# Row vectors turned on VectorE, squares summed by TensorE, and loads and passes spread more evenly in a kernel of layer norm, attention and a ternary feed-forward

## The edit

The tile `stat` holds a mean, 1/std, maximum and minimum of each row, one row of x a partition. Where these are needed along the free axis, they were written to DRAM element by element; now VectorE turns them in 32x32 blocks, and four stores of whole rows write them. The two squared halves are no longer added on VectorE: TensorE accumulates both in PSUM, and there are four buffers of squares. VectorE's steps in a macro tile are 12 instead of 8, with the plan, the maxima and the square roots (on ScalarE) at other steps. The range passes moved into the projections are those of rows 256 to 511 from macro tile 6 on, in place of rows 0 to 255 from macro tile 7 on. In the first attention pass a slot has 3 (later 2) units of x and 6 tiles of wf, and normalising comes after the slot's third tile. In macro tile 0, two transposes of macro tile 1 move into the V matmuls.

```diff
-    sq = [at(f"sq{i}", [128, 512], BF16, RG + 8 * KB + KB * i) for i in range(2)]
-    sqs = [at(f"sqs{i}", [128, 512], BF16, RG + 10 * KB + KB * i) for i in range(2)]
+    sq = [at(f"sq{i}", [128, 512], BF16, RG + 8 * KB + KB * i) for i in range(4)]
...
         if m == 2:
-            order = tm[:8] + [t for p in zip(fm, tm[8:]) for t in p] + fm[len(tm) - 8:]
+            order = tm[:8] + fm + tm[8:]
+        elif m == 3:
+            order = tm[:2] + [t for p in zip(fm, tm[2:6]) for t in p] + fm[4:] + tm[6:]
         else:
-            n = min(len(tm), 8)
-            order = [t for p in zip(fm, tm) for t in p] + tm[n:] + fm[n:]
+            order = [t for p in zip(fm, tm[:4]) for t in p] + fm[len(tm[:4]):] + tm[4:]
...
     def early_range(m, lc):
-        return m >= 7 and lc < 2
+        return m >= 6 and lc >= 2
...
+    late = [u for u in range(4 * NM) if not early_range(u // 4, u % 4)]
     for s in range(NS):
-        per = [("tm", s, g) for g in range(8) if not early_range(s, g // 2)]
-        for k in range(3 if s < 7 else 9):
-            if nwf < 64:
-                per.insert(2 * k + 1, ("wf", 0, nwf))
-                nwf += 1
+        n = 3 if s < WSLOT else 2
+        per = [("tm", u // 4, 2 * (u % 4) + h) for u in late[:n] for h in range(2)]
+        late = late[n:]
+        for k in range(min(6, 64 - nwf)):
+            per.insert(2 * k + 1, ("wf", 0, nwf))
+            nwf += 1
...
         for s in range(NS):
-            if s >= 1:
-                e.wait_ge(s_sr, MCN * s)
-            q_load(s + 1)
             for k, t in enumerate(tiles2[s]):
+                if k == 2:
+                    if s >= 1:
+                        e.wait_ge(s_sr, MCN * s)
+                    q_load(s + 1)
...
-                if k == 1:
+                if k == 5 or k == len(tiles2[s]) - 1 < 5:
                     for lc in range(4):
                         r = s * 512 + lc * 128
                         if s >= 1:
                             e.wait_ge(s_yst[lc], 16 * s)
...
-        def norm_sum(m, j):
-            e.wait_ge(s_sq, 8 * m + 2 * j + 2)
-            if 4 * m + j >= 2:
-                e.wait_ge(s_nm, 4 * m + j - 1)
-            e.tensor_tensor(out=sqs[j % 2][:], in0=sq[0][:], in1=sq[1][:], op=A.add).then_inc(s_sqs, 1)
...
+        def proj_rows(m):
+
+            e.wait_ge(s_mean, min(4 * (m + 2) + 4, 4 * NM))
+            if m > 1:
+                e.wait_ge(s_rs, 16 if m == 2 else units_of(m - 1)[-1] + 1)
+                e.wait_ge(s_rowr if m > 2 else s_rowm, 64 * (m - 2) if m > 2 else 64)
+            wait_self()
+            lo = min(m + 1, NM - 2)
+            e.transpose(out=prow[:], in_=stat[:, lo:lo + 2, :, :].rearrange("p a b c -> p (a b c)")).then_inc(s_pr, 1)
...
         for m in range(2, NM):
-            for u in range(4 * TM, 4 * TM + 4) if m == 2 else units_of(m - 1) if m < NM - 1 else ():
-                rstds(u // 4, u % 4)
             todo = plan[m]
-            for r in range(8):
-                for t in todo[r * len(todo) // 8:(r + 1) * len(todo) // 8]:
+            for r in range(12):
+                for t in todo[r * len(todo) // 12:(r + 1) * len(todo) // 12]:
...
-                if m >= TM:
+                if m >= TM and r < 8:
                     scale(m, r)
-                if m >= TM and r in (1, 2):
-                    norm_max(m - 1, r + 1)
-                if r in (3, 5, 7):
-                    norm_sum(m, r // 2 - 1)
-            norm_max(m, 0)
-            norm_sum(m, 3)
-            norm_max(m, 1)
-        norm_max(NM - 1, 2)
+                if r == 1 and m > 2:
+                    norm_max(m - 1, 3)
+                if r == (8 if m == NM - 3 else 6):
+                    for u in range(4 * TM, 4 * TM + 4) if m == 2 else units_of(m - 1) if m < NM - 1 else ():
+                        rstds(u // 4, u % 4)
+                    if m + 1 < NM:
+                        proj_rows(m)
+                if r in (6, 8, 10):
+                    norm_max(m, r // 2 - 3)
...
-                if k == 0 and s:
+                if k == 2 and s:
                     normalise(s - 1)
...
         def norm_mm(m, j):
             q = 4 * m + j
-            e.wait_ge(s_sqs, q + 1)
+            e.wait_ge(s_sq, 2 * q + 2)
...
-            e.matmul(pb[norm_bank(m, j)][:], ones_b[:], sqs[j % 2][:], start=True, stop=True).then_inc(s_nm, 1)
+            for i in range(2):
+                inst = e.matmul(pb[norm_bank(m, j)][:], ones_b[:], sq[(2 * j + i) % 4][:], start=(i == 0),
+                                stop=(i == 1))
+            inst.then_inc(s_nm, 1)
...
                 for r in range(4 if m == 1 else 0, 12):
                     by_group(m, r, (wkT, wqT, wvT)[r // 4])
-                    if r in (6, 8, 10):
-                        norm_mm(m, r // 2 - 3)
-                norm_mm(m, 3)
+                    if r in (4, 6, 8, 10):
+                        norm_mm(m, r // 2 - 2)
...
-        def row_store(k, m, ready, done):
-            e.wait_ge(ready, 4 * m + 4)
-            e.dma_start(out=rows[k, m], in_=stat[:, m, k, :], allow_slow_non_contiguous=True).then_inc(done, 16)
+        def row_store(k, m, col, done):
+            for b in range(4):
+                e.dma_start(out=d_rows[k, m * 512:(m + 1) * 512].rearrange("(c b i) -> b c i", b=4, i=32)[b],
+                            in_=prow[32 * b + col:32 * b + col + 4, :]).then_inc(done, 16)
```

More of the change, by code:

```diff
@@ L148, in build @@
     tmpr = sb("tmpr", [128, 4], F32)
+    frow = [sb(f"frow{i}", [128, 32], F32) for i in range(4)]
     assert _pk[0] <= RG + 12 * KB
@@ L169, in build @@
     mn2 = sb("mn2", [128, 2, 4], F32)
+    prow = sb("prow", [128, 32], F32)
     c_bivf = at("c_bivf", [3, 64], F32, RA + 30 * KB)
@@ L180, in build @@
     f_bank = (6, 7, 2, 3)
-    t_bank = ((4, 5, 6), (4, 5, 6, 7), (6,))
+    t_bank = ((4, 5, 6), (0, 1), (6,))
     def sem(name):
@@ L206, in build @@
     s_ob = [sem(f"OBSTORE{i}") for i in range(4)]
-    s_sq, s_sqs, s_nm, s_nr = sem("SQUARE"), sem("SQSUM"), sem("NORMMM"), sem("NORMRED")
+    s_sq, s_nm, s_nr = sem("SQUARE"), sem("NORMMM"), sem("NORMRED")
+    s_pr, s_fr = sem("PROJROWS"), sem("FFNROWS")
     s_nq, s_nsq, s_eb = sem("NORMMAX"), sem("NORMSQRT"), sem("EXPBIAS")
@@ L300, in build @@
         tiles2.append(per)
-    assert nwf == 64
+    assert nwf == 64 and not late
+    last_late = {m: max(g for per in tiles2 for k, m_, g in per if k == "tm" and m_ == m) for m in range(NM)}
     flat2 = [t for per in tiles2 for t in per]
@@ L318, in tr_bank @@
     def tr_bank(m, t):
+        if m == 1 and t >= 48:
+            return 4 + t % 2
         return t_bank[m][t % len(t_bank[m])]
@@ L456, in wait_self @@
             e.wait_ge(s_vself, nv[0])
+        e.memset(stat[:].rearrange("p a b c -> p (a b c)"), 0.0)
         e.memset(c_eps[:], EPS)
@@ L587, in vector_prog @@
             wq_cast(g)
-        norm_sum(0, 0)
-        norm_sum(0, 1)
         wq_cast(2)
@@ L595, in vector_prog @@
                 fold_evict(k)
[L596 to L599, removed]
+        for j in range(2):
             norm_max(0, j)
@@ L603, in vector_prog @@
             normed_tokens(1, lc)
[L604 to L617, removed]
+            if lc == 1:
+                norm_max(0, 2)
+                norm_max(0, 3)
+        for lc in range(4):
+            moments(2, lc)
+            if lc > 1:
+                norm_max(1, lc - 2)
+            normed_tokens(2, lc)
+        norm_max(1, 2)
         for lc in range(4):
             unit_stats(4 * TM + lc)
-        norm_max(1, 2)
+        proj_rows(1)
         norm_max(1, 3)
         for m in range(2, NM):
-            for u in range(4 * TM, 4 * TM + 4) if m == 2 else units_of(m - 1) if m < NM - 1 else ():
-                rstds(u // 4, u % 4)
             todo = plan[m]
-            for r in range(8):
-                for t in todo[r * len(todo) // 8:(r + 1) * len(todo) // 8]:
+            for r in range(12):
+                for t in todo[r * len(todo) // 12:(r + 1) * len(todo) // 12]:
                     if t[0] == "fm":
@@ L670, in stats2_end @@
             cols = slice(4 * s, 4 * s + 4)
-            late = slice(2, 4) if early_range(s, 0) else slice(0, 4)
+            late = slice(0, 2) if early_range(s, 3) else slice(0, 4)
             then_self(e.tensor_max(out=hi[:, late], in0=mx2[:, 0, late], in1=mx2[:, 1, late]))
@@ L687, in stats2_end, with ffn_row_tiles @@
             e.tensor_mul(out=rmul[:, cols], in0=tmpr[:], in1=rstd).then_inc(s_rm, 1)
+        def ffn_row_tiles(half):
+            e.wait_ge(s_rm, 8 * half + 8)
+            mean = nmx[:].rearrange("p a b -> p (a b)")[:, 32 * half:32 * half + 32]
+            then_self(e.tensor_copy(out=mean.rearrange("p (a b) -> p a b", b=4),
+                                    in_=stat[:, 8 * half:8 * half + 8, 1, :]))
+            wait_self()
+            e.transpose(out=frow[2 * half][:], in_=mean).then_inc(s_fr, 1)
```

(95 more changed lines are left out.)

## The program it belongs to

```python
xn = _layernorm(x, axis=-1)
x = x + _L0_attn_ref(xn, Wq, bq, Wk, bk, Wv, bv, bias_weight) + _L0_ffn_ref(xn, weight)

# attention: q, k, v = xn @ W.T + b per head; metric and bivector terms are bilinear in q and k
logits = einsum('bhldi,bhmdi->bhlm', q_w, k) * scale + bias
out = einsum('bhlm,bhmdi->bhldi', softmax(logits), v)

# ffn
scale = mean(abs(w));  w_q = clip(round(w / (scale + 1e-8)), -1, 1) * scale
s_x = max(abs(xn), axis=-1) / 127;  x_q = clip(round(xn / s_x), -127, 127) * s_x
out = einsum('bsi,oi->bso', x_q, w_q)
```

## Baseline

| what | before |
|---|---|
| time, median of 3 executions | 4272.07 us (4262.05 to 4275.44) |
| the profiled execution: its time | 4281.68 us |
| its span on the slowest core | 4280.1 us |
| PE busy | 3785.8 us (88%) |
| DVE busy | 2402.4 us (56%) |
| ACT busy | 1747.5 us (41%) |
| DMA moved | 694.97 MB, mean 162 GB/s |
| mean granted TensorE clock of the cores | 0.922 to 0.936 |

### One profiled run, no edit

One profiled execution on the slowest core, in us unless ns is written; L12 is line 12 of the kernel. 1 busy time (PEld: TensorE's weight loads), 2 busy tenths in 40 slices (PEclk: granted clock), 3 DMA queues, 4 the chain that ended last, 5 costly groups with the idle time before them and its releaser, 6 DMA issues.

```text
span 4280.1 us, 62876 instructions; the slowest of 8 cores (4252.6 to 4280.1 us)
## 1 busy us (share of the span) xinstructions
PE 3785.8 (88%) x21192; PEld 2103.8 (49%) x21192; DVE 2402.4 (56%) x2333; ACT 1747.5 (41%) x2692; POOL 298.9 (7%) x380
## 2 busy tenths in 40 slices
PE   6776979978787779999999993998999999999998
PEld 3432433333333334466555662564555666665565
DVE  4344556665556654157666556664566657656660
ACT  4330111111111111177666772664555555555555
POOL 1000000000000000000010101010111110101110
PEclk8898988888898889999997996889999999999999
DMA  8739887666765666366667788665344344334430
GB/s 280 148 122 191 218 176 166 167 174 176 171 171 165 161 177 132 99 193 200 206 177 192 216 203 219 153 169 155 115 159 149 113 141 151 129 112 163 141 116 30
DMA packets 179040, 694.97 MB, mean 162 GB/s; under 512 B 20832, under 2 KB 94560, under 8 KB 108592
## 3 DMA queue, kind: packets, MB, share of 16 engines
q1 hardware_dynamic: 133312, 599.84, 50.5%
q0 software_dynamic: 17776, 65.95, 6.6%
q10 hardware_dynamic: 27648, 25.18, 2.1%
HBM read 640.46 MB, written 50.42 MB: 161 GB/s over the span
## 4 chain that ended last, share of the span: by engine, by line
PE 50%; DMA 27%; DVE 16%; issue 5%; SPq 1%; ACT 1%; DVEq 0%; POOL 0%; ACTq 0%; POOLq 0%
PE pb L1088 14%; PE pb L1074 13%; PE pb L926 11%; DMA ring<-xf 11%; DMA ring<-x 11%; PE pb L1103 10%; DVE st_bn L484 4%; DVE mn L473 2%; DMA y_scr<-xs 2%; DVE mx L472 2%; DMA ring<-wf 2%; DVE mn L511 2%; DVE mx L510 2%; DVE wfp L738 1%; DVE xn L555 1%
## 5 line engine op out<-in xcount | busy, mean ns | idle before, releaser
L893 ACT ACTIVATE expS<-pb,eb 128x512 bf16<-128x512 f32 x2048 | 1403.6, 688 | 996.9 <-PE pb L1074 958.2
L1088 PE MATMUL pb<-Vres,expS 128*128 128x257 bf16 x8192 | 1280.6, 279 | 37.4 <-ACT expS L893 19.0
L1074 PE MATMUL pb<-q,Kres 128*128 128x512 bf16 x4096 | 1257.8, 390 | 9.1 <-issue 6.8
L1088 PEld LDWEIGHTS pb<-Vres,expS 128*128 128x128 bf16 x8192 | 817.1, 100 | 627.5 <-issue 164.4
L926 PE MATMUL pb<-wvT,xn 128*128 128x512 bf16 x2048 | 495.7, 404 | 1.8 <-ACT sq L803 1.8
L1103 PE MATMUL pb<-wiT,xi 128*128 128x512 bf16 x2048 | 455.2, 381 | 19.1 <-DVE yt L765 17.4
L926 PE MATMUL pb<-xn,wqT 128*128 128x512 bf16 x2048 | 463.7, 387 | 0.0
L1074 PEld LDWEIGHTS pb<-q,Kres 128*128 128x128 bf16 x4096 | 408.4, 100 | 76.0 <-issue 3.6
L926 PE MATMUL pb<-xn,wkT 128*128 128x512 bf16 x1920 | 432.6, 389 | 2.7 <-ACT wkT L821 2.7
L555 DVE TENSOR_TENSOR xn<-ring,bc 128x2048 bf16<-128x2048 f32 x104 | 238.0, 2289 | 289.8 <-DMA ring<-xf 288.8
L484 DVE BATCH_NORM_STATS2 st_bn<-ring 128x6 f32<-128x512 f32 x496 | 302.2, 678 | 141.8 <-DMA ring<-x 141.8
(11 more groups left out here) (109 smaller groups left out, 1528.4 us busy)
## 6 DMA issues: line engine op xcount, KB each, us to landing
ring<-xf SPq DMA_DIRECT2D x232, 1024.0 KB, 8.8
ring<-x SPq DMA_DIRECT2D x216, 1024.0 KB, 11.8
ring<-wf SPq DMA_DIRECT2D x64, 1024.0 KB, 7.2
out<-yt POOLq DMA_DIRECT2D x64, 256.0 KB, 6.0
wkl<-wk POOLq DMA_DIRECT2D x8, 1024.0 KB, 16.9
ring<-wv POOLq DMA_DIRECT2D x8, 1024.0 KB, 9.2
k_scr<-ob ACTq DMA_DIRECT2D x64, 128.0 KB, 12.7
q_scr<-ob ACTq DMA_DIRECT2D x64, 128.0 KB, 11.0
```

The costliest lines, as they stand in the source:

```text
L893: e.activation(out=expS[i % 4][:], in_=pb[s_bank[i % 3]][:], func=ACT.Exp, bias=eb[:]).then_inc(s_ex, 1)
L1074: inst = e.matmul(pb[s_bank[i % 3]][:], K_res[:, d, mc * 128:(mc + 1) * 128], q2[s % 2][:, d, :], start=(d == 0), stop=(d == 1))
L1088: inst = e.matmul(pb[lc][:, 0:HD + 1], expS[i % 4][:, lc * 128:(lc + 1) * 128], V_res[:, mc, 0:HD + 1], start=(mc == 0), stop=(mc == MCN - 1))
```

## Forecast, written ahead of the run

Once TensorE's waits shrink, loading was taken to limit the projections. From 4272 us, 200 for the projections and 110 for the first attention pass left 3962; predicted 3965 us, 8 in 10 between 3860 and 4140.

## Timing with the edit

Run time went down by 11.7%.

The ratio of the time after to that of before is 0.883, with a 95% interval of 0.878 to 0.888. The profiled execution took 3762.51 us, another 3776.65 us; beside them the kernel before took 4262.05 to 4275.44 us. (In three further executions of the kernel after, the cores of one die ran at a mean granted clock of 0.83 to 0.86, and the executions took 4288.80 to 4372.41 us; the ratio leaves them out, as it leaves out the disturbed one of before.)

The account below looks back on a forecast made before the run.

Parts of the forecast that it names:

- the step that the prediction valued at nothing: Row stores: turned rows replace 4-byte stores on a queue held to be off the path; credited with nothing.
- The direction and the waits: Whole kernel: faster at 0.91; TensorE stops 162.2 us for maxima, 99.8 for sums of squares, 64.1 for the \|wf\| sum.
- The limit of loading: Projections after the change: loads limit, 19.7 MB and about 79 us of full DMA a macro tile, which was put at 95 us.
- The projections: Stage before attention: macro tiles from 113.2 to 95 us, 18 us on eleven of them, 200 us in all.
- The first pass: First attention pass: slots from 68 to about 63 us and most of a 64.1 us wait gone, 60 + 50 = 110 us.
- The sums on TensorE: Projections: the sum of squares leaves VectorE, adding 64 matmuls, 14 us, counted within the 200 us gain.
- The clock: Projections: about 30 us of each 113.2 us macro tile are gaps and the lower clock behind them, not split.

## Afterwards

### Why the prediction was wrong

Forecast were 3965 us, 307 less than before; measured were 3762.51 and 3776.65 us, about 500 less. The main cause of the gain is the step that the prediction valued at nothing: "the turned rows replace 4-byte stores on a queue off the path; I give them nothing". With the turned rows as the only change to the kernel before, the ratio was 0.895, against 0.883 for the whole change. That is 0.105 of 0.117, nine tenths; the rest of the change without the turned rows gave 0.084. The stores moved only 2 KB each, but they held up the ring loads: in the kernel before, packets longer than 2 us add up to 462.2 us of all 16 engines, in the kernel after to 2.4 us, and with the turned rows alone to 2.4 us too. With 42 of the 45 stores merely added to the kernel after, waited for by nobody, the ratio rose from 0.883 to 0.933.

The queue was not off the path either. In the first pass it also carries the stores of the normalised rows, for which SyncE waits before it loads on; that wait made 103 us of the chain of waits in the kernel before, and is on it no more with the turned rows alone. The Trainium skill, "DMA: Bandwidth & Descriptors", section "Rules for kernel authors", says that a strided last dimension becomes one descriptor per element and should be rearranged so that it is contiguous. The traces count packets and not descriptors, 16 of 128 B for such a store. They agree that it is dear (45 of them, with 1.7 to 14.5 us of engine time in long packets behind each, 6.3 in the median), though what is dear is the other transfers' time: the packets of one such store took under 0.2 us each, those of the loads behind it 7.7 to 8.6 us.

Point by point:

- **The direction and the waits were right.** TensorE's waits for maxima, sums and the |wf| sum (162.2, 99.8 and 64.1 us) did fall, to 4.3, 0 and 0 us.
- **The limit of loading was mis-sized.** The prediction took 174 GB/s at a DMA share of 0.70 for 79 us of full DMA a macro tile, and therefore put the new macro tile at 95 us. It measured 84.6 us, TensorE's own work (82.9 us of projections and 8 norm matmuls), with 214 GB/s at a share of 0.63. The share of before contained held-up packets: windows of 5 us with 26 GB/s at a share of 1.63. Divided out, the rate at full share comes to an estimated 249 GB/s before (174 / 0.70) and 340 GB/s after (214 / 0.63), and single windows reach over 400 (one of 5 us with the turned rows alone: 414).
- **The projections:** 11 macro tiles at 28.6 us less (113.2 - 84.6) are 315 us; predicted were 200.
- **The first pass:** predicted 110 us, measured 177. That is 57 us a slot (912 / 16) and not the 63 forecast, from 68 (1089 / 16). Here twelve tiles a slot, and normalising and the residual loads behind the third tile, were named as the cause. They are a sufficient one (with the element-by-element stores put back and the new slots kept, the pass took 917 us), but so is the other (turned rows with the old slots: 912 us). The traces point to SyncE's wait for the stores of the normalised rows: 304.2 us in the pass before, 177.1 us with the new slots and the old stores, 222.4 us with the turned rows alone. In both it is off the chain of waits, and TensorE works through. That this wait alone made the difference no run shows, since the ring loads were held up as well.
- **The sums on TensorE** were credited by themselves. With turned rows, they bring nothing in the old order (1569 for 1565 us until the attention) and 112 us in the new one (1490 for 1602), where the norm matmuls stand earlier.
- **The clock** was named but not sized. Between 400 and 1835 us of before it averaged 0.89, with 1202.8 us busy for 5254 matmuls; at the 0.216 us that a matmul takes after (1185.67 / 5490) these would be 1135 us. So about 68 of the 336 us were clock. It follows TensorE's rests, as these windows of before show (PEclk is the third number from the end; 0.50 is the lower of the two levels, 1.2 of 2.4 GHz):

```profile
1205.00:1210.00 5.00, 0.96 (x5) 0.23 (x3) 4.72 (x7) 0.00 (x0) 0.00 (x0) 1.00 0.00 0
1210.00:1215.00 5.00, 0.00 (x0) 0.00 (x0) 5.00 (x3) 0.00 (x0) 0.00 (x0) 0.52 0.00 0
1215.00:1220.00 5.00, 2.04 (x5) 0.80 (x6) 3.39 (x8) 2.53 (x4) 1.11 (x2) 0.50 0.56 177
```

The effects overlap. The turned rows alone gave 0.105, everything else alone 0.084, together 0.117 and not 0.189. With turned rows the old order costs 80 us up to the attention; with the new order the stores cost 166 us there and nearly nothing in the first pass. Why a 2 KB store holds up the loads stays open. It isn't confined to the core that stores: of the packets over 2 us on the profiled core (core 3) that don't start within 14 us behind a store of its own, 78% of the time lies that far behind a store of core 2, in windows that cover 13% of the rest. Where on the way the loads of several cores are held up, no run separated. The same page of the Trainium skill, section "Specifications", states that transfers below 512 B are done as a read-modify-write; no run here shows whether that is the reason, and the turned stores, in runs of 128 B, are below it too and cause no such standstill.

### What to carry to other kernels

A transfer of 2 KB can be among the most expensive of a kernel: judge a DMA by what the other queues do beside it, in windows of a few microseconds, and not by its bytes or by whether someone waits for it. A high DMA share with a low rate in GB/s is the sign; a busy share then isn't demand, and a limit worked out from it is too low. Look at the other cores' stores too, where a stretch has none of its own beside it. Where one engine's order and another's hold-up meet in the same wait, undo each by itself in both kernels, since their gains don't add up.

### What the runs showed of the hardware

- A store of 128 x 4 fp32 values from SBUF to DRAM with single elements as runs was followed by stretches of about 10 us in which all queues together moved 2 to 26 GB/s in 5 us, where neighbouring windows moved over 300. The same values as runs of 32 elements (four stores of 0.5 KB) left nearly no packet over 2 us (17 of them in the whole span of the kernel after).
- These stretches reach other cores: on every core, 93 to 95% of the time of packets over 2 us starts within 14 us behind such a store of the core or of its neighbour (windows that cover 33 to 35% from 400 to 2900 us; the core's own stores alone account for 55 to 70%).
- Loads land sooner without these stores: with the turned rows as the only change, the median of the 1 MB tiles of x went from 11.8 to 7.1 us, and of xf from 8.8 to 6.4 us.
